# A graph layer on one core: TensorE takes the adjacency strips in twos, two projections and then two applications

## The edit

From strip 2 on (pair i is strips 2i and 2i + 1; the loop over pairs starts at 1), TensorE projects both strips of a pair and then applies both: LAST's products of the first strip, the 32-row products of the first, those of the second, and LAST's products of the second. VectorE turns all of the pair's first strip, then chunks 0 to 2 of the second, and only then adds the halves of the first strip's projection; chunk 3 of the second, `turn_t`, and the second strip's steps follow. ScalarE, from pair 2 on, moves its blocks of both LAST chunks ahead of the pair's first `copy_hi`; in pair 1 it keeps the order by strips. The loads' order and waits, the buffers, GpSimd's work and every single operation stay the same.

```diff
--- before.py
+++ after.py
@@ -409,9 +409,15 @@
                 move_last(0, 1, True)
                 copy_hi(0, 1)
                 spread(1)
-                with act.Fori(1, PAIRS) as i:
+
+                for b in range(2):
+                    strip(1, b)
+                with act.Fori(2, PAIRS) as i:
                     for b in range(2):
-                        strip(i, b)
+                        move_last(i, b, False)
+                    for b in range(2):
+                        copy_hi(i, b)
+                        spread(i * 2 + b)
 
                 def copy_yT(n):
                     c = ORDER[n]
@@ -529,16 +535,9 @@
                     dst = t_rep[:, b, :, :].rearrange("p k (h d) -> p h k d", h=2)
                     v.transpose(dst, src).then_inc(t_made, 1)
 
-                def strip(i, b):
-                    dve.wait_ge(applied[b], i * TURN)
-                    dve.wait_ge(last_applied[b], i * TURN)
-                    turn_chunk(i, b, 0)
-                    turn_chunk(i, b, 1)
-                    turn_chunk(i, b, 2)
-                    add_halves(i * 2 + b, b)
-                    turn_chunk(i, b, 3)
-                    turn_last(i, b)
-                    turn_t(i * 2 + b, b)
+                def turn_rows(i, b, chunks):
+                    for g in chunks:
+                        turn_chunk(i, b, g)
 
                 turn_chunk(0, 0, 0)
                 turn_chunk(0, 0, 1)
@@ -554,8 +553,19 @@
                 add_halves(1, 1)
                 turn_t(1, 1)
                 with dve.Fori(1, PAIRS) as i:
-                    for b in range(2):
-                        strip(i, b)
+                    dve.wait_ge(applied[0], i * TURN)
+                    turn_rows(i, 0, range(ROWS4))
+                    dve.wait_ge(last_applied[0], i * TURN)
+                    turn_last(i, 0)
+                    dve.wait_ge(applied[1], i * TURN)
+                    turn_rows(i, 1, range(3))
+                    add_halves(i * 2, 0)
+                    turn_chunk(i, 1, 3)
+                    turn_t(i * 2, 0)
+                    add_halves(i * 2 + 1, 1)
+                    dve.wait_ge(last_applied[1], i * TURN)
+                    turn_last(i, 1)
+                    turn_t(i * 2 + 1, 1)
 
                 def copy_quadrant(a):
                     dve.wait_ge(rows4_final, 2 * QUADRANTS)
@@ -706,11 +716,23 @@
                     project_chunk(1, 0, c)
                 apply(1, 0, 1)
                 project_chunk(1, 0, LAST)
-                with pe.Fori(1, PAIRS - 1) as i:
+
+                def apply_pair(i):
+
+                    pe.wait_ge(t_made, i * 2 + 1)
+                    apply_last(i, 0)
+                    apply_rows4(i, 0)
+                    pe.wait_ge(t_made, i * 2 + 2)
+                    apply_rows4(i, 1)
+                    apply_last(i, 1)
+
+                project(1, 1)
+                apply_pair(1)
+                with pe.Fori(2, PAIRS - 1) as i:
+                    project(i, 0)
                     project(i, 1)
-                    apply(i * 2, i, 0)
-                    project(i + 1, 0)
-                    apply(i * 2 + 1, i, 1)
+                    apply_pair(i)
+                project(PAIRS - 1, 0)
                 project(PAIRS - 1, 1)
                 apply(STRIPS - 2, PAIRS - 1, 0)
 
```

## What the kernel has to compute

```python
h = jnp.maximum(_layernorm(x, axis=-1), 0.0)              # 5120 x 64
u = par_u[0] * par_u[1] * (diag_u[:, None] * h[:2048] @ W_u) + h[:2048]
i = par_i[0] * par_i[1] * (diag_i[:, None] * h[2048:] @ W_i) + h[2048:]
e = jnp.concatenate([u, i], axis=0)
t = adj @ (adj.T @ e)
mu, var = jnp.mean(t, axis=-1, keepdims=True), jnp.var(t, axis=-1, keepdims=True)
return x + (t - mu) * jax.lax.rsqrt(var + 1e-5) * ln_gamma + ln_beta + h
```

## Where the time went without the edit

| | |
|---|---|
| median time | 395.0 us |
| profiled execution | 394.82 us, span 392.8 us, granted TensorE clock 1.0 |
| PE, DVE, ACT, POOL busy | 96%, 70%, 54%, 39% |
| chain that ended last | PE 91% of the span (line 640 43%, line 658 36%, line 670 9%) |
| DMA | 348 GB/s in slices 2 to 14 of 40, mostly 280 to 330 in slices 15 to 34 |
| L515 DVE, turning of a moved LAST | 2261 ns each |
| L523 DVE, `add_halves` | 679 ns each |
| L530 DVE, `turn_t` | 664 ns each |
| L383 ACT, `copy_hi` | 369 ns each |
| L510 DVE, idle before | 46.6 us in all |

### Profiler output for the unedited kernel

How to read it: one execution, slowest core, us unless ns; L and a number is a source line. 1 busy time by engine, 2 the same in 40 slices (tenths; PEclk the granted TensorE clock), 3 DMA queues, 4 the chain that set the end, 5 groups by cost and what they waited for, 6 DMA issues and landing times.

```text
span 392.8 us, 10757 instructions
## 1 busy us (share of the span) xinstructions
PE 378.6 (96%) x4512; PEld 203.0 (52%) x4512; DVE 274.8 (70%) x267; ACT 210.2 (54%) x414; POOL 153.6 (39%) x160
## 2 busy tenths in 40 slices
PE   7698999999999999999999999999999999999985
PEld 6465463645455453645455463545545463545354
DVE  3858955898776775777687676768776676877136
ACT  2555653876836547292745638292745638283022
POOL 3559742632633623506062441506152341605013
PEclk9999999999999999999999999999999999999999
DMA  7999999999999999899898989999798989100002
GB/s 233 352 348 348 348 348 348 349 348 349 349 348 348 348 325 313 298 310 297 258 326 281 315 297 303 305 300 305 253 326 290 309 300 308 54 2 0 2 28 108
DMA packets 106071, 107.79 MB, mean 274 GB/s; under 512 B 2376, under 2 KB 104776, under 8 KB 106056
## 3 DMA queue, kind: packets, MB, share of 16 engines
q1 hardware_dynamic: 105760, 107.55, 85.3%
q10 hardware_dynamic: 296, 0.02, 0.1%
HBM read 106.25 MB, written 1.31 MB: 274 GB/s over the span
## 4 chain that ended last, share of the span: by engine, by line
PE 91%; POOL 4%; DVE 1%; DMA 1%; ACT 1%; issue 1%; ACTq 0%; POOLq 0%; DVEq 0%
PE t_ps L640 43%; PE acc L658 36%; PE acc L670 9%; POOL at L282 2%; DMA at<-in_L_gnn_diag_i_dram 1%; POOL resid L305 1%; PE acc L630 1%; PE acc L720 1%; POOL e_sb L282 1%; PE t_ps L720 1%; PE acc L727 0%; DVE a_in L563 0%; ACTq L335 0%; ACT at L345 0%; PE turn L620 0%
## 5 line engine op out<-in xcount | busy, mean ns | idle before, releaser
L510 DVE STREAM_TRANSPOSE at<-a_in 128x1024 f32<-128x1024 f32 x160 | 184.3, 1209 | 46.6 <-issue 25.5
L277 POOL TENSOR_TENSOR moved<-a_in,zero_sb 32x512 f32<-32x512 f32 x114 | 117.7, 1032 | 185.7 <-DMA a_in<-in_adj_dram 178.5
L640 PE MATMUL t_ps<-a_in,e_sb 128*64 128x256 f32 x1600 | 177.9, 380 | 0.4 <-POOL e_sb L282 0.3
L640 PEld LDWEIGHTS t_ps<-a_in,e_sb 128*64 128x64 f32 x1600 | 112.9, 137 | 70.4 <-issue 14.7
L658 PE MATMUL acc<-at,t_rep 32*64 32x512 f32 x2560 | 142.7, 590 | 1.6 <-DVE t_rep L530 1.6
L378 ACT COPY moved<-a_in 32x512 f32<-32x512 f32 x190 | 116.9, 615 | 6.7 <-DMA a_in<-in_adj_dram 2.1
L658 PEld LDWEIGHTS acc<-at,t_rep 32*64 32x64 f32 x2560 | 54.6, 132 | 87.2 <-issue 85.0
L390 ACT COPY tT_q<-tT_sb 32x256 f32<-32x256 f32 x160 | 64.6, 404 | 19.4 <-DVE tT_sb L523 16.0
L383 ACT COPY tT_hi<-t_ps 64x256 f32<-64x256 f32 x20 | 7.4, 369 | 118.1 <-PE t_ps L640 118.1
L515 DVE STREAM_TRANSPOSE at_last<-moved 128x2048 f32<-128x2048 f32 x19 | 43.0, 2261 | 0.0
L523 DVE TENSOR_TENSOR tT_sb<-t_ps,tT_hi 64x512 f32<-64x512 f32 x20 | 13.6, 679 | 38.0 <-ACT tT_hi L383 38.0
(11 more groups left out here) (68 smaller groups left out, 92.8 us busy)
## 6 DMA issues: line engine op xcount, KB each, us to landing
a_in<-in_adj_dram SPq DMA_DIRECT2D x100, 1024.0 KB, 8.1
resid<-in_x_dram SPq DMA_DIRECT2D x5, 256.0 KB, 4.5
out_dram<-a_in SPq DMA_DIRECT2D x5, 256.0 KB, 2.0
at<-in_L_gnn_W_u_dram SPq DMA_DIRECT2D x2, 16.0 KB, 3.6
at<-in_L_gnn_W_i_dram SPq DMA_DIRECT2D x2, 16.0 KB, 3.2
at<-in_L_gnn_par_u_dram ACTq DMA_DIRECT2D x1, 0.0 KB
at<-in_L_gnn_par_i_dram ACTq DMA_DIRECT2D x1, 0.0 KB
at<-in_L_gnn_ln_gamma_dram ACTq DMA_DIRECT2D x1, 0.2 KB
```

The source lines that it names most:

```text
L277: gp.tensor_tensor(dst, src, zero, ALU.subtract).then_inc(last_moved[b], 1)
L510: v.transpose(dst, src).then_inc(turned[b][g], TURN // 2)
L640: ins = t.matmul(t_ps[o:o + D, b, 0:W], e_sb[:, c * CHUNK + r, :], a_in[:, slot, r, :], start=(c == 0 and r < 2), stop=(c == CHUNKS - 1 an ...
```

## Forecast, written ahead of the run

The prediction took TensorE to bound the loop: 395.0 us, less 3 for fewer weight switches, plus 4.3 for two waits in pair 1, gives 396.3 us, range 392 to 401.

## Measured

About level: a run takes 0.49% more time than it did.

The changed kernel takes 396.64 us (median of 9 executions), the kernel before 395.0: ratio 1.0049, 95% interval 1.0038 to 1.0060. It is a little slower, by about 1.6 us.

A forecast was written before the change was run, and what follows sets the result against it.

The forecast's parts named there:

- TensorE bounds the loop: Steady strips: TensorE idles nowhere, so only what shortens its stream or makes it wait counts.
- The halved switches: Pairs 1 to 8: each loses two switches between 128-row and 32-row weights, about 0.3 us; 2.5 to 3.5 us less, say 3.
- Two waits in pair 1: Pair 1, once only: TensorE waits 2.3 us for strip 2's product and 2 us for strip 3's; plus 4.3.
- The later pairs just fit: Pairs after pair 1, about 34.7 us each: ScalarE has 3 us of slack before copy_hi is wanted at 43.6.
- the landing of the second strip's LAST: Later pairs: loads start 1.7 us after the first projection, take 30.1 at 348 GB/s; LAST lands near 34, moved by 40.5.
- VectorE has the second product about 3 us before its use: Later pairs: VectorE finishes the second strip's product about 3 us before TensorE uses it.
- The strongest way to be slower: Every pair: loads land 5 us later than reckoned, copy_hi waits 2 us in seven pairs; about 408 us; slower overall 0.10.

## Afterwards

### Why the prediction was right

The time was forecast as 396.3 us, the old time less 3 for the switches and plus 4.3 for two waits at the start of the loop; it is 396.64. The main cause: TensorE waits twice, 1.9 us each by the record of waits and 4.3 us together from start to start, for the turned products of the first pair that it takes in twos, because VectorE, which still comes from the old order there, turns three chunks of the second strip before it adds the halves of the first. With VectorE's order in that pair alone changed the kernel took 392.16 us, 4.5 us less than the change as made (4.3 of them in pair 1, by the two traces) and 0.7% less than the kernel before, and both waits were gone from its trace.

- **TensorE bounds the loop.** Right: in the trace after, it is busy without a gap in every pair from the second on, while VectorE, ScalarE and GpSimd all idle. A move of other engines' work costs only where the product comes late.
- **The halved switches give 2.5 to 3.5 us, said as 3.** Right: a pair went from 35.11 to 34.77 us, 0.34 each. With the two waits away, in the kernel with VectorE's order changed, the loop gained 2.7 us in all (290.38 us from the projection of strip 3 to the 32-row products of strip 18, 293.08 before); 3 was a little high. That it was the switches was shown by putting the second strip's 128-row products ahead of its 32-row ones again, with the two projections still in a row: a pair took 35.10 us and the kernel 399.88. The starts in the old trace (7.05 us where sixteen groups at a pitch of 0.43 need 6.88, and 1.82 where four need 1.72) were the right place to read the price; the 0.81 us that the weight load waits at a switch is not, since the products ahead of it still stream in that time. The Trainium skill, "TensorEngine Tiling (Array Packing)", Key Properties, says that changing the tiling mode, not just the tile, drains TensorE. The traces agree in that the first weight load behind each change waits 0.81 us, others 0.25 to 0.29.
- **Two waits in pair 1 cost 4.3 us.** Right in cause and size: forecast as 2.3 and 2, measured as 2.07 and 2.20. The sum comes out to a tenth because the two err in opposite ways; that closeness is luck, the mechanism is not. The first wait comes of the place of the addition in VectorE's order; the second of the same lateness together with ScalarE's ten moves (6.36 us), which stood between the spread of one strip and copy_hi of the next. With VectorE's order changed the moves stood there still, and the second wait was gone as well. When ScalarE made the moves first, the second wait went too, but the first grew to 3.2 us, since copy_hi then stood behind moves that wait for a load, which landed at 69.4 us.
- **The later pairs just fit, with 3 us of slack.** Right that they fit, with the slack set too large: ScalarE was free for copy_hi 4.2 us ahead in pair 2, 1.25 in pair 3 and 2.0 to 2.8 in the others. The term that was off is the landing of the second strip's LAST, said to be near 34 us after the pair begins, measured as 34.4 to 36.0 from pair 3 on. The stated parts of that term, 1.7 us until the loads start and 30.1 at the full rate, add up to 31.8 only; the forecast does not say where its other 2 us come from. That VectorE has the second product about 3 us before its use is as forecast: ready at 123.71 in pair 2, used 6.87 us after the 32-row products begin at 120.03, so 3.2 us early.
- **The strongest way to be slower, loads that come late in every pair, at about 408 us.** It did not happen. The loads became uneven, with slices down to 156 GB/s where the kernel before kept 253 or more in its loop, but no wait of TensorE goes back to them after pair 1; and with VectorE's order in pair 1 changed the dips were still there (to 180 GB/s) while the time fell to 392.16 us. The price of this case was also set high: in that kernel copy_hi came 0.9 us late behind the moves in pair 2, and the product was still ready at 110.82 us for a use at 113.05, so an estimate from these two numbers is that 2 us of lateness would not have reached TensorE.

What stays open: how often the half-rate clock after a wait adds to the changed kernel's own time. Its profiled execution shows none behind the two waits; three of its nine executions took 397.5 to 398.2 us and the six others 396.4 to 396.7, and the one of these three that has a trace lost its 1.1 us before the changed part begins, at a clock of 0.50 from 12.3 to 17.5 us.

### What to carry to other kernels

When the order of a bound engine's work changes at a point in the middle of a loop, lay out the first turn by itself: the engines that feed it come from the old order, and a feed that is early enough in every later turn can be late once. Here that single turn cost 4.3 us and outweighed the 2.7 us gained in all pairs together. A switch between weight shapes on TensorE is priced from start to start of the product groups against their pitch, not from the wait of the weight load.

### What the runs showed of the hardware

Waits of two to three microseconds of TensorE cost more than their length in some executions. Behind a wait of 1.9 us (with the second strip's order put back) eight products of 128 x 512 took 3.42 us at a granted clock of 0.54, close to the level of 1.2 GHz; behind a wait of 3.2 us (with ScalarE's moves first) 3.41 us at 0.55. In the opening of the changed kernel's own trace a wait of 1.9 us until 9.53 us, with three of 0.6 to 0.8 behind it, was followed by 0.50 from 12.3 to 17.5 us. Behind its two waits of 1.9 us in pair 1 the clock stayed at 1.00, and the eight products behind the first took 1.87 us. The Trainium skill, "TensorE: Matmul & The Clock Gate", Part 1, says that the throttled state is the default and that activity releases it; the traces agree in that the lower level came back behind waits. They also show that a wait of the same length is followed by it in one place or execution and not in another; no run here shows what decides that.
